# Value products of an attention stage issued for two key blocks at a time, with six probability buffers

## What was changed

The value products of an even block are held back and issued directly ahead of those of the odd block after it, at the place where the odd block's stood before. There are six probability buffers in place of four; waits that count by buffer follow `NPROB`.

```diff
-        NPROB = 4
+        NPROB = 6
         probs = [sb(f"probs{i}", [P, QUAD, HALF]) for i in range(NPROB)]
...
-        PV_LAG = 3
+        PV_LAG, PV_GROUP = 3, 2
         ORDER = [((0, k), k - PV_LAG) for k in range(PV_LAG, NB)] + [((1, k), NB - PV_LAG + k) for k in range(PV_LAG)]
...
                             if two:
                                 rows_until(q + 2, g2, done, PACE[n * QUAD + h])
                                 done = PACE[n * QUAD + h]
-                        pv(q, g, b, kv)
+                        if kv % PV_GROUP == PV_GROUP - 1:
+                            for i in range(PV_GROUP):
+                                pv(q, g, b, kv - PV_GROUP + 1 + i)
```

## The computation

```python
q, k, v = split(layernorm(x) @ W_packed + b_packed)      # 16 heads of 16 features
scores = einsum('bhqd,bhkd->bhqk', qh, kh) / 4
probs  = softmax(where(causal, scores, -inf))
attn   = einsum('bhqk,bhkd->bhqd', probs, vh)
x = x + layernorm(joined(attn) @ W_out + b_out)
x = x + layernorm(soft_moe(layernorm(x)))
```

## Baseline

| | |
|---|---|
| median of 3 runs | 3190.88 us (3190.36 to 3194.05) |
| the profiled execution, its time and its span | 3191.3 us, 3189.5 us |
| TensorE busy | 2930.0 us (92%) |
| VectorE busy | 2261.5 us (71%) |
| ScalarE busy | 1445.4 us (45%) |
| maxima L637, VectorE | x768, 955 ns each |
| exponentials L599, ScalarE | x1536, 492 ns each |
| value products L744, TensorE | x3072, 332.9 us busy |
| column products L725, TensorE | x1536, 455.9 us busy |
| row products L700, TensorE | x1536, 459.9 us busy |

### Its profile

The page is one execution under the profiler, slowest core; times in us unless marked ns, Lnnn a source line. Parts: engine busy times, 40 slices in busy tenths (PEclk is TensorE's granted clock), DMA queues, the critical chain, the costliest instruction groups (busy, mean ns, idle before and its releaser), DMA issues. The chain is left out here.

```text
span 3189.5 us, 57742 instructions
## 1 busy us (share of the span) xinstructions
PE 2930.0 (92%) x20896; PEld 2052.0 (64%) x20896; DVE 2261.5 (71%) x3172; ACT 1445.4 (45%) x2420; POOL 765.8 (24%) x833
## 2 busy tenths in 40 slices
PE   8969999999999998599699999999999995999998
PEld 4633333333333333255488888888888885999998
DVE  7977776777767774288678887788887883555554
ACT  4534766767667677000122233232332322565564
POOL 4530212121212122244222222222222220010111
PEclk9977999999999999565799999999999998999999
DMA  6783545454536360466534433344333344555663
GB/s 211 267 220 64 90 78 91 77 91 79 90 68 100 69 101 21 148 193 183 178 75 121 94 92 89 87 98 111 93 88 86 87 120 155 210 201 203 211 212 107
DMA packets 364918, 395.53 MB, mean 124 GB/s; under 512 B 19537, under 2 KB 316882, under 8 KB 354258
## 3 DMA queue, kind: packets, MB, share of 16 engines
q1 hardware_dynamic: 364754, 393.15, 48.5%
HBM read 224.01 MB, written 168.30 MB: 123 GB/s over the span
## 5 line engine op out<-in xcount | busy, mean ns | idle before, releaser
L637 DVE TENSOR_REDUCE att_mx<-att_row_ps 128x1 f32<-128x1024 f32 (+7 forms) x768 | 710.6, 955 | 280.3 <-PE att_row_ps L703 268.2
L599 ACT ACTIVATE att_probs<-att_col_ps 128x512 f32<-128x512 f32 (+3 forms) x1536 | 675.2, 492 | 352.1 <-PE att_col_ps L725 339.9
L1231 PE MATMUL disp_ring<-moe_phi,moe_xfT 128*128 (+1 forms) x4096 | 487.5, 278 | 31.8 <-ACT disp_kept L1194 27.0
L1231 PEld LDWEIGHTS disp_ring<-moe_phi,moe_xfT 128*128 128x128 f32 x4096 | 480.7, 194 | 51.2 <-ACT disp_kept L1194 35.0
L700 PE MATMUL att_row_ps<-att_k,att_q 96*128 96x512 bf16 (+3 forms) x1536 | 459.9, 343 | 54.1 <-DMA att_k<-parts 25.1
L725 PE MATMUL att_col_ps<-att_q,att_k 99*128 99x512 bf16 (+3 forms) x1536 | 455.9, 336 | 40.7 <-ACT att_probs L599 20.5
L1218 POOL TENSOR_TENSOR disp_probs<-disp_probs,disp_inverse 128x1024 f32<-128x1024 f32 x128 | 301.1, 2352 | 797.4 <-DVE disp_inverse L1147 797.4
L1245 PE MATMUL disp_slots_ps<-disp_xf,disp_probs 128*128 128x256 f32 x2048 | 466.6, 381 | 5.9 <-POOL disp_probs L1218 5.9
L1199 ACT ACTIVATE disp_probs<-disp_probs 128x1024 f32<-128x1024 f32 x128 | 135.3, 1057 | 741.9 <-DVE disp_probs L1131 741.9
L1245 PEld LDWEIGHTS disp_slots_ps<-disp_xf,disp_probs 128*128 128x128 f32 x2048 | 381.8, 191 | 54.1 <-POOL disp_probs L1218 6.9
L725 PEld LDWEIGHTS att_col_ps<-att_q,att_k 99*128 99x128 bf16 x1536 | 142.6, 98 | 359.3 <-issue 250.0
(11 more groups left out here) (114 smaller groups left out, 3856.1 us busy)
## 6 DMA issues: line engine op xcount, KB each, us to landing
logits<-disp_kept SPq DMA_DIRECT2D x128, 512.0 KB, 5.1
comb_rows<-logits SPq DMA_DIRECT2D x64, 1024.0 KB, 5.2
parts<-qkv_parts SPq DMA_DIRECT2D x64, 384.0 KB, 2.8
att_q<-parts SPq DMA_DIRECT2D x192, 128.0 KB, 5.0
att_k<-parts SPq DMA_DIRECT2D x192, 128.0 KB, 7.6
v_ones<-qkv_v_ones SPq DMA_DIRECT2D x16, 1024.0 KB, 5.5
att_v<-v_ones SPq DMA_DIRECT2D x32, 512.0 KB, 10.3
att_T<-att_o_sb SPq DMA_DIRECT2D x32, 512.0 KB, 3.2
```

The costliest lines, as they stand in the source:

```text
L599: ins = act.activation(probs[i][:, h, 0:width], col_ps[slot][:, 0:width], ACT.Exp, scale=float(HD) ** -0.5)
L637: ins = dve.tensor_reduce(dst, src, AX.X, ALU.max)
L1231: ins = pe.matmul(ring[slot][:, b, :], xfT[:, e, b * S + t * P:b * S + (t + 1) * P], phi_sb[:, e, bass.ds(c * P, P)], start=(e == 0), stop ...
```

## Timing with the edit

New time over old: 1.0106, so slower.

| | before | changed |
|---|---|---|
| median of 4 runs | 3191.48 us (3190.36 to 3194.05) | 3227.84 us (3221.25 to 3228.99) |
| ratio | | 1.0106, 95% interval 1.0092 to 1.0121 |
| value products L744, TensorE busy | 332.9 us | 288.8 us |
| maxima L637, VectorE busy, idle before them | 710.6 us, 280.3 us | 709.1 us, 316.2 us |
| exponentials L599, ScalarE busy, idle before them | 675.2 us, 352.1 us | 658.9 us, 377.8 us |

The kernel is 36 us slower. The loss lies in attention: ScalarE starts to copy its last output tile at 1286.8 us before and at 1322.3 us after, and from there to the end of the span it is 1902.7 us and 1903.8 us. The granted clock is the same in both, so it has no part in the difference.

The account below looks back on a forecast made before the run. TensorE was taken to set the pace in attention. 44 us saved on visits, less 12 us of row-tile waits and 4 us in the last two quads, gave 28 us net: 3163 us, range 3145 to 3184.

Parts of the forecast that it names:

- Fewer visits save 0.23 us each, 44 us in all: Attention stage, TensorE: 192 of 384 visits to the value products go away, at 0.23 us each, saving 44 us.
- VectorE has two row tiles, 1.9 us of work, for the 1.85 us of absence: Attention, during paired value products: VectorE has two row tiles of 955 ns, 1.9 us, while TensorE is away 1.85 us.
- TensorE's waits for row tiles double, 12 us: Attention: TensorE's waits for free row tiles, 11.6 us in 600, double over 32 quads, costing 12 us.
- ScalarE costs only in the last two quads, 4 us: Attention's last two quads, without row products: ScalarE sets the pace, losing 0.35 us in each of 12 pairs, 4 us.
- The six buffers cost nothing by themselves: Probability buffers in attention: six take away no time of their own, since scores run at most three blocks ahead.
- The way to the other side: Attention: longer absence bunches row products, TensorE waits 0.3 us more at each of 384 blocks, 115 us; slower, chance 0.07.

## Looking back

### Why the prediction was wrong

The measured time is 3227.84 us against 3191.48 us before, 36 us slower; forecast were 3163 us, 28 us faster, with a range of 3145 to 3184. The main cause: while TensorE does two blocks of value products in one go (1.86 us for two blocks of 512 columns, 1.00 us for one), it hands nothing to VectorE and ScalarE. They run dry, and afterwards TensorE waits for them to free their two row tiles and three score tiles in PSUM. Between the starts of TensorE's matmuls, the gaps ahead of row products grew from 2.00 to 3.82 us a quad, those ahead of score products from 1.01 to 1.95, against 1.65 us saved; 2.51 us of the growth are gaps that end within 0.06 us of the instruction that frees the tile. With the row maxima cut to 128 columns, and all matmuls the same, the pairs were 12 us faster than single blocks (3119.2 against 3131.0 us), so 48 us hang on the length of VectorE's reductions. With the exponentials cut to 128 columns as well they were 25 us faster (3087.2 against 3112.3 us), so 13 us more hang on the length of ScalarE's.

- **Fewer visits save 0.23 us each, 44 us in all.** Right, and a little low. Visits and the gaps ahead of them fell by 1.65 us a quad, 53 us over 32 quads, and the busy time of the value products by 44.1 us. The Trainium skill, in TensorEngine Tiling (Array Packing), section Key Properties, says that changing the tiling mode drains TensorE. The trace agrees that going over costs something: a visit costs about 0.15 us whatever its length and 0.08 to 0.10 us ahead of it, and two blocks without a change between them pay this once. The value products are also float32 among bf16 products, and no run here tells the two apart.
- **VectorE has two row tiles, 1.9 us of work, for the 1.85 us of absence.** This step failed. The count of tiles was taken for a full queue. In the trace of the change VectorE had 0.75 us of one reduction left when the pair at 451.88 us began, nothing behind it, and then stood for 1.76 us. Over 144 pairs it had 1.0 us left in the median, and ran out within 101 of them; ScalarE, given 1.5 us of work by the same count, had 0.6 us and ran out within all. The kernel before already showed it: VectorE's breaks around single visits were 1.14 and 0.89 us, so the tiles were not full there either. The pace at which row products are issued is fixed by the program's order.
- **TensorE's waits for row tiles double, 12 us.** Mis-sized: the gaps ahead of row products grew by 1.82 us a quad, 58 us. The sum also slipped: the 11.6 us are those of 600 us, some 19 quads, so that to double them over 32 quads would be 20 us. But two things made it small. It started from the waits of the matmuls alone, 11.6 us in 600, while the same wait at the weight loads was 42.6 us. And it scaled a small wait where the spacing of the work changes: from 453.74 to 457.67 us, between two pairs, VectorE gets in one burst the groups that had been spread around two single visits, and each takes it 1.1 to 1.2 us.
- **ScalarE costs only in the last two quads, 4 us.** The last two quads took 48.9 us against 47.9, 1 us more. But the gaps ahead of score products grew in every quad, by 0.94 us, 30 us in all, and no term stood for that.
- **The six buffers cost nothing by themselves.** Right: with them alone the kernel took 3193.06 us against 3194.3 us, ratio 0.9997 (0.9987 to 1.0006). The reason given, that scores run at most three blocks ahead, is not exact: with pairs they run four ahead of the block held back, so four buffers would not do.
- **The way to the other side** was named with the right mechanism: the longer absence bunches the row products, with 0.12 us of waiting a block as the break-even. The gaps grew by 2.81 us a quad of 12 blocks, 0.23 us a block. A chance of 0.07 for it was too small.

The sum as measured: 53 us saved, 58 us given back ahead of row products, 30 us ahead of score products, 2 us ahead of mask products, 37 us slower.

One attempt to feed VectorE ahead of the pair, with two more row products right before it, made it worse, 3267.93 us. At the place looked at, the last of them was for a tile still being read, and the value products stood behind it.

What stays open: half of the added gaps ahead of score products (0.52 of 1.06 us a quad) remained with short exponentials. Most of them, 0.34 us, come after blocks that have only 128 columns anyway, so this run didn't shorten what they wait for. How much of them is the exponential and how much the way of a tile from TensorE to ScalarE and back was not measured apart.

### What to carry to other kernels

When an engine that feeds others through a few tiles has its work batched, compare the longest time it hands nothing on with the work that lies ready at that moment in the trace, not with the number of tiles times the work of one. Read the breaks of the fed engines around the single visits: if they run dry there already, a longer visit makes them run dry longer, and they return the time as waits when the batch ends. Count waits of weight loads with those of the matmuls, or better, add up the gaps between matmul starts.

### What the runs showed that was not expected

An engine at 71% busy (VectorE) and one at 69% (ScalarE, 500 to 700 us) still help to set the time in a stage where TensorE is at 93%. With maxima of 128 columns, which take VectorE to 29% in that stretch, the kernel with single blocks went from 3194.3 to 3131.0 us. Of that, 22 us fall ahead of the first stored quad (its last copy started at 313.9 us and then at 291.5 us), and the usual quad went from 30.7 to 29.1 us. With short exponentials besides, it went on to 3112.32 us.
